# Four graph layers on one core: dense pass and layer 0 in one block, two products of layer 0 issued next to each other, and gathers eight groups ahead in layer 2

## The edit

- The dense pass and layer 0 become one block. Each engine's list of dense rounds takes up the first rounds of layer 0 as soon as its dense rounds run out (`then`), and goes on with the rest (`begun`). Most tiles of layer 0 now lie in tiles of the dense pass, and the first group of layer 0 waits for the last reader of each. Some results of layer 0 move to other PSUM banks.
- `EARLY` is 40 instead of 36: GpSimd gathers 40 groups before it starts on layer 0's own list, and 9 groups (36 tiles) within it, instead of 13 (52 tiles).
- In layer 0 the product with `wm1e` (32 rows, partitions 0 to 31) is issued ahead of the one with `wm1`, so that it follows the product with `wu1x[D:P]` (64 rows, partitions 64 to 127).
- In layer 2 GpSimd gathers group r and then adds the sums of group r - 8, not r - 4.

```diff
@@ constants @@
-EARLY = 36
+EARLY = 40
...
@@ rounds @@
-def rounds(eng, groups, skew, step, alone=0):
+def rounds(eng, groups, skew, step, alone=0, begun=0, then=None):
 
     first = max((skew + 3) // 2, (alone + 1) // 2) * 2
     last = groups // 2 * 2
-    for r in range(first):
+    for r in range(begun, first):
         step(Group(0, r))
     with eng.Fori(first // 2, last // 2) as pair:
         step(Group(pair, 0))
         step(Group(pair, 1))
     for r in range(last, groups + skew):
         step(Group(0, r))
+        if then is not None and r >= groups:
+            then(Group(0, r - groups))
...
@@ build @@
 
         prepare(nc, k)
-        dense(nc, k)
-        layer0(nc, k)
+        with ExitStack() as passes:
+            of_nodes = dense(nc, k, passes)
+            of_edges = layer0(nc, k, passes, of_nodes)
+            dense_and_layer0(nc, k, of_nodes, of_edges)
         layer1(nc, k)
...
@@ dense becomes five functions of the same steps, without a block of its own @@
-def dense(nc, k):
+def dense(nc, k, ctx):
...
+    own.sync, own.gpsimd, own.vector, own.scalar, own.tensor = sync, gpsimd, vector, scalar, tensor
+    own.x1_out, own.x2_out, own.ln0, own.ln1, own.added2 = x1_out, x2_out, ln0, ln1, added2
+    own.h0t_done, own.h1t_done, own.ut_done, own.t0_done = h0t_done, h1t_done, ut_done, t0_done
+    own.u1_done, own.u2_done, own.t1_done = u1_done, u2_done, t1_done
+    own.rows, own.cen0, own.cen1, own.res0, own.squares, own.h0t, own.ut = rows, cen0, cen1, res0, squares, h0t, ut
+    return own
...
+def first_of_all(g):
+
+    return isinstance(g.pair, int) and g.n == 0
@@ layer0: the same; its tiles lie in those of dense @@
-def layer0(nc, k):
+def layer0(nc, k, ctx, before):
...
+    attr = sb("l0_attr", [P, 2, TG, ED])
+    cen = before.rows[:, :, :, :].rearrange("p b (t s) d -> p b t s d", s=2)
+    squares = sb("l0_squares", [P, 3 * TG * D])
+    sq_in = squares[:, 0:2 * TG * D]
+    sq_up = squares[:, 2 * TG * D:]
+    stats = sb("l0_stats", [P, 3 * TG])
+    roots = sb("l0_roots", [P, 3 * TG])
+    inverse = sb("l0_inverse", [P, 3 * TG])
+    ht = before.cen0[:, :, :, :].rearrange("p b j d -> p b (j d)")
+    at = before.ut[0:ED, :, :]
+    hid = before.h0t
+    msg = sb("l0_msg", [H, 2, GS])
+    agg = before.res0[:, :, :, :].rearrange("p b j d -> p b (j d)")
+    ut = before.squares[:, 1].rearrange("p j d -> p (j d)")
+    x1 = before.cen1[:, 0, :, :].rearrange("p (b t) d -> p b t d", b=2)
+    h1 = before.cen1[:, 1, :, :].rearrange("p (b t) d -> p b t d", b=2)
+    h1t = sb("l0_h1t", [P, GS // 2])
+    zeros = sb("l0_zeros", [P, CLEAR, D + 1])
...
+        def late(r):
+
+            return min(LATE_TILES, r + 2 * min(r, 3))
+
+        def step(r):
+            for n in range(late(r.n), late(r.n + 1)):
+                gather_tile(pool, Group(0, EARLY + n // TG), n % TG, x_homes(k), k.x_gathered, k.pool_wait)
+            g = r - 3
+            if g.within(EG):
+                if first_of_all(g):
+                    for b in range(2):
+                        pool.wait_ge(before.x1_out[b], (DG + 1 - b) // 2 * 16)
+                scatter_group(pool, g, x1, ln1, g.n * 5 + 1, k.x1_table, k.last_idx,
+                              scattered, k.pool_wait)
...
@@ layer0, tensor @@
-                        pe.matmul(k.bank[4][:, :], k.wu1a[:, :], agg[:, g.buf, :], start=True, stop=False)
-                        pe.matmul(k.bank[4][:, :], k.wu1x[D:P, :], ht[D:P, g.buf, :], start=False, stop=True).then_inc(u1_done, 1)
-                        pe.matmul(k.bank[2][:, :], k.wm1[:, :], ht[:, g.buf, :], start=True, stop=False)
-                        pe.matmul(k.bank[2][:, :], k.wm1e[:, :], at[:, g.buf, :], start=False, stop=True).then_inc(m1_done, 1)
+            if g.within(EG):
+                pe.wait_ge(scanned, g.n + 1)
+                if first_of_all(g):
+                    pe.wait_ge(before.ln1, DG * 5)
+                if g.from_first():
+                    pe.wait_ge(ut_done, g.n)
+                pe.matmul(k.bank[3][:, :], k.wu1a[:, :], agg[:, g.buf, :], start=True, stop=False)
+                pe.matmul(k.bank[3][:, :], k.wu1x[D:P, :], ht[D:P, g.buf, :], start=False, stop=True).then_inc(u1_done, 1)
+            g = r - 1
+            if g.within(EG):
+                pe.wait_ge(at_done, g.n + 1)
+                if first_of_all(g):
+                    pe.wait_ge(before.ut_done, DG * 2)
+                if g.from_first():
+                    pe.wait_ge(hid_done, g.n)
+                pe.matmul(k.bank[4][:, :], k.wm1e[:, :], at[:, g.buf, :], start=True, stop=False)
+                pe.matmul(k.bank[4][:, :], k.wm1[:, :], ht[:, g.buf, :], start=False, stop=True).then_inc(m1_done, 1)
...
+def dense_and_layer0(nc, k, nodes, edges):
+
+    with nc.Block(no_gpsimd_drain=True) as block:
+        @block.sync
+        def _(sp):
+            begin = edges.sync(sp)
+            rounds(sp, DG, 5, nodes.sync(sp), then=begin)
+            rounds(sp, EG, 0, begin, alone=6, begun=5)
+            for b in range(2):
+                sp.wait_ge(nodes.x2_out[b], (DG + 1 - b) // 2 * 16)
+            sp.wait_ge(edges.cleared, EG * 16)
+
+        @block.gpsimd
+        def _(pool):
+            unrolled(EARLY, 0, nodes.gpsimd(pool))
+            unrolled(EG, 3, edges.gpsimd(pool))
+            for b in range(2):
+                pool.wait_ge(edges.scattered[b], (EG + 1 - b) // 2 * TG * 16)
+
+        @block.vector
+        def _(vec):
+            vec.memset(edges.zeros[:, :, :], 0.0).then_inc(edges.zeroed, 1)
+            begin = edges.vector(vec)
+            rounds(vec, DG, 4, nodes.vector(vec), then=begin)
+            rounds(vec, EG, 5, begin, begun=4)
+
+        @block.scalar
+        def _(act):
+            begin = edges.scalar(act)
+            rounds(act, DG, 4, nodes.scalar(act), then=begin)
+            rounds(act, EG, 4, begin, begun=4)
+
+        @block.tensor
+        def _(pe):
+            begin = edges.tensor(pe)
+            rounds(pe, DG, 4, nodes.tensor(pe), then=begin)
+            rounds(pe, EG, 4, begin, begun=4)
...
@@ layer2 @@
         PACK = 6 + 2 * TG
+        AHEAD = 8
...
-                    g = r - 4
+                    g = r - AHEAD
...
-                unrolled(EG, 4, step)
+                unrolled(EG, AHEAD, step)
```

More of the change, by code:

```diff
@@ L739, in back @@
     return EG - 1 - g.n
-def dense(nc, k):
[L748 to L805, removed]
-                sp.wait_ge(k.attr_copied, 32)
[L808 to L871, removed]
-                        scale_rows(vec, ln1, cen1[:, g1.buf], inverse[:, 1, :], cen1[:, g1.buf])
-                rounds(vec, DG, 4, step)
-            @block.scalar
-            def _(act):
-                def step(r):
-                    g = r - 1
-                    if g.within(DG):
-                        act.wait_ge(t0_done, g.n + 1)
-                        if g.from_first():
-                            act.wait_ge(u1_done, g.n * 2)
-                        act.activation(h0t[:, :], k.bank[0][:, 0:HALF], ACT.Copy).then_inc(h0t_done, 1)
-                    g = r - 3
-                    if g.within(DG):
-                        act.wait_ge(t1_done, g.n + 1)
-                        if g.from_first():
-                            act.wait_ge(self_done, g.n)
-                        act.activation(h1t[:, :], k.bank[2][:, 0:HALF], ACT.Copy).then_inc(h1t_done, 1)
-                    def relu(g, c):
-                        if g.within(DG):
-                            act.wait_ge(u1_done, g.n * 2 + c + 1)
-                            if g.from_first():
-                                act.wait_ge(u2_done, g.n)
-                            act.activation(ut[:, c, :], k.bank[4 + c][:, 0:HALF], ACT.Relu, bias=k.bu1[:, 0:1]).then_inc(ut_done, 1)
-                    g = r
-                    if g.within(DG):
-                        act.wait_ge(ln0, g.n * 5 + 2)
-                        act.activation(squares[:, 0], cen0[:, g.buf], ACT.Square, scale=0.125).then_inc(sq0_done, 1)
-                        act.wait_ge(ln0, g.n * 5 + 3)
-                        act.activation(roots[:, 0, :], roots[:, 0, :], ACT.Sqrt, bias=k.eps_col[0:NP, 0:1]).then_inc(rooted0, 1)
-                    relu(r - 1, 0)
-                    g = r - 2
-                    if g.within(DG):
-                        act.wait_ge(ln1, g.n * 5 + 3)
-                        act.activation(squares[:, 1], cen1[:, g.buf], ACT.Square, scale=0.125).then_inc(sq1_done, 1)
-                    relu(r - 1, 1)
-                    if g.within(DG):
-                        act.wait_ge(ln1, g.n * 5 + 4)
-                        act.activation(roots[:, 1, :], roots[:, 1, :], ACT.Sqrt, bias=k.eps_col[0:NP, 0:1]).then_inc(rooted1, 1)
-                rounds(act, DG, 4, step)
-            @block.tensor
-            def _(pe):
-                def turn(g, rows_in, to, done):
-                    for j in range(NG // 2):
-                        mm = pe.transpose(k.bank[to][:, j * NP:(j + 1) * NP],
```

(250 more changed lines are left out.)

494 lines of the change are left out of this document (239 added, 255 removed).

## What the kernel has to compute

```python
h = relu(layernorm(x))
# layer 0: message network over the edges, summed by dst, then an update network
hid  = relu(concat(h[src], h[dst], edge_attr) @ w_m1 + b_m1)
agg  = segment_sum(hid @ w_m2 + b_m2, dst)
x    = x + h + relu(concat(h, agg) @ w_u1 + b_u1) @ w_u2 + b_u2
# layer 1: a product per relation type, the mean over the in-degree, and a self product
h = relu(layernorm(x));  x = x + mean_by_dst(h[src] @ W[type]) + h @ self_weight + bias
# layer 2: attention, softmax over the edges of one src
h = relu(layernorm(x));  x = x + segment_sum(softmax_by_src(cos(h[src], h[dst])) * h[dst], src)
# layer 3: mean over dst, relu, layernorm with gamma and beta
h = relu(layernorm(x));  x = x + layernorm(relu(mean_by_dst(h[src] @ W.T + b))) * gamma + beta
```

## The kernel as it stood

| what | us |
|---|---|
| time, median of 3 runs (lowest, highest) | 2787.38 (2786.94, 2793.69) |
| the profiled execution: its own time | 2792.04 |
| the profiled execution: its span in the trace | 2790.3 |

### One profiled run, no edit

The page is one execution under the profiler, slowest core; times in us unless marked ns, Lnnn a source line. Parts: engine busy times, 40 slices in busy tenths (PEclk is TensorE's granted clock), DMA queues, the critical chain, the costliest instruction groups (busy, mean ns, idle before and its releaser), DMA issues. The chain is left out here.

```text
span 2790.3 us, 35971 instructions
## 1 busy us (share of the span) xinstructions
PE 1920.3 (69%) x8621; PEld 1169.1 (42%) x8621; DVE 2178.0 (78%) x4438; ACT 1141.5 (41%) x2999; POOL 2010.7 (72%) x1778
## 2 busy tenths in 40 slices
PE   3788776999998688888884777777774445666200
PEld 1566654444444222232223776676664222332100
DVE  3899996788886799999995888888885999788300
ACT  1455553555554666666661433333332112222100
POOL 1777773777775666666655888888886777788887
PEclk9988996999999899999995555555555555555555
DMA  5344442222221111111111333333333663122222
GB/s 181 113 127 127 127 130 81 55 59 66 62 63 42 43 42 42 43 44 44 45 39 32 49 44 49 45 45 48 44 49 71 238 231 110 19 9 12 14 15 15
DMA packets 186078, 189.40 MB, mean 68 GB/s; under 512 B 115076, under 2 KB 125182, under 8 KB 185746
## 3 DMA queue, kind: packets, MB, share of 16 engines
q1 hardware_dynamic: 85647, 136.28, 15.3%
q0 software_dynamic: 100352, 52.39, 14.2%
HBM read 114.55 MB, written 82.90 MB: 71 GB/s over the span
## 5 line engine op out<-in xcount | busy, mean ns | idle before, releaser
L1350 DVE SCALAR_TENSOR_TENSOR l_z<-l_types,relcol,bank 128x2048 f32<-128x2048 f32 x196 | 454.1, 2338 | 16.1 <-PE bank L1474 14.2
L1451 PE MATMUL bank<-l_z,l_wrel 128*64 128x512 f32 x1568 | 382.3, 609 | 94.6 <-DVE l_z L1350 91.6
L1748 PE MATMUL bank<-l_v,l_equal 128*128 128x65 f32 x1568 | 346.0, 419 | 48.2 <-DVE l_equal L1614 26.3
L1586 POOL DMA_INDIRECT sum_table<-l_sums,l_add_ring x196 | 310.3, 1583 | 83.3 <-issue 58.2
L1748 PEld LDWEIGHTS bank<-l_v,l_equal 128*128 128x128 f32 x1568 | 338.2, 332 | 66.0 <-issue 66.0
L697 POOL DMA_INDIRECT out_dram<-slots,last_idx x196 | 305.9, 1561 | 66.3 <-issue 64.1
L692 POOL DMA_INDIRECT slots<-in_x_dram,src_idx x196 | 208.7, 1065 | 153.7 <-issue 118.4
L697 POOL DMA_INDIRECT x_table<-slots,last_idx x196 | 194.8, 994 | 138.4 <-DVE slots L1381 86.6
L697 POOL DMA_INDIRECT x_table<-l_x,last_idx x196 | 202.7, 1034 | 82.4 <-issue 54.4
L692 POOL DMA_INDIRECT slots<-sum_table,src_back x196 | 204.6, 1044 | 66.7 <-issue 53.9
L692 POOL DMA_INDIRECT slots<-x_table,src_back x196 | 202.4, 1033 | 59.6 <-issue 49.2
(11 more groups left out here) (282 smaller groups left out, 4606.8 us busy)
## 6 DMA issues: line engine op xcount, KB each, us to landing
x_table<-res SPq DMA_DIRECT2D x96, 256.0 KB
sum_table<-l_zeros SPq DMA_DIRECT2D x49, 292.5 KB
l_types<-type_row SPq DMA_DIRECT2D x49, 256.0 KB, 3.2
l_key_row<-src_row SPq DMA_DIRECT2D x49, 256.0 KB, 3.8
l_node_sums<-sum_table SPq DMA_DIRECT2D x16, 780.0 KB, 6.2
rows<-in_x_dram SPq DMA_DIRECT2D x48, 256.0 KB
l_outs<-x_table SPq DMA_DIRECT2D x16, 768.0 KB, 8.4
out_dram<-l_outs SPq DMA_DIRECT2D x16, 768.0 KB, 4.0
```

Of the source, the lines that this page charges most:

```text
L1350: vec.scalar_tensor_tensor(out=z[:, n % 2], in0=types[:, g.buf], scalar=k.relcol[:, n * WIDE:n * WIDE + 1], in1=k.bank[g.buf][:, :].unsque ...
L1451: pe.matmul(k.bank[3 + g.buf][at:at + D, :], wrel[:, n, :], z[:, n // WIDE % 2, n % WIDE, :], start=n < 2, stop=n >= PAIRS - 2).then_inc(z ...
L1586: pool.indirect_dma_start(k.sum_table[:, :], bass.IndirectOffsetOnAxis(ap=add_ring[:, g.buf, t:t + 1], axis=0), sums[:, g.buf, t, :], None ...
L1748: mm = pe.matmul(k.bank[5 * g.buf][:, t * (D + 1):(t + 1) * (D + 1)], equal[:, u, t * P:(t + 1) * P], v[:, u, :], start=u == 0, stop=u == ...
```

## Forecast, written ahead of the run

The prediction took TensorE to bound layer 0 and GpSimd layer 2, with GpSimd and VectorE respectively close behind. About 20 us (dense pass and layer 0) plus 16 us (layer 2) gave 36 us: 2751 us, 8 in 10 between 2728 and 2774.

## Timing with the edit

Change in run time: +0.31%.

| kernel | median us (lowest, highest) | ratio to the kernel before, 95% interval |
|---|---|---|
| before, timed beside it | 2787.38 (2785.11, 2793.69) | 1 |
| changed | 2800.19 (2795.01, 2802.47) | 1.0031 (1.0017, 1.0046) |

The change makes the kernel 0.31% slower by the ratio, about 9 us, where 36 us of gain were forecast. The two medians lie 12.8 us apart (0.46%), at the upper end of the interval. The profiled execution of the changed kernel took 2795.01 us (span 2793.2 us), the fastest of its five. That of the kernel before took 2792.04 us, above its own median. So a difference of the two traces flatters the change by some microseconds.

The account below looks back on a forecast made before the run.

Parts of the forecast that it names:

- The two products of layer 0: Layer 0, TensorE: the 32-row product beside the 64-row one costs almost nothing, about 1.05 us less a group, about 27 us.
- GpSimd's round in layer 0: Layer 0: four scatters and one late tile take GpSimd 8.3 us, so about 30 rounds win only 0.27 us each.
- The seam between dense pass and layer 0: Where layer 0 begins: 16 tiles moved forward fill GpSimd's idle 35.2 us; first scatter some 5 us later, 7 us lost.
- the net 20 us: Dense pass and layer 0 together: about 27 us won in layer 0, less the loss at the seam, about 20 us.
- Layer 2: Layer 2, GpSimd full: four more groups gathered in 20.0 us of starting idle are worth 21 us, counted 16 for VectorE.
- the slower outcome: Products do not overlap; layer 2 is VectorE-bound, GpSimd's four added groups cost up to 32 us: about 2805 us, chance 0.03.

## Review

### Why the prediction was wrong

The prediction was 2751 us, 36 us under the kernel before; measured was 0.31% above it. It named TensorE as the limit of layer 0 and GpSimd as the limit close behind it and in layer 2. Its sum had 20 us for dense pass and layer 0 (27 us won in layer 0, 7 us lost where layer 0 begins) and 16 us for layer 2. In the traces 0.5 us were won in the first and 3.2 us lost in the second.

**The two products of layer 0 (27 us forecast, 0 measured).** This step failed first. The prediction took the pair of 64-row products of the dense pass, on partitions 0 to 63 and 64 to 127, as proof that any two products on different partitions overlap. In the changed kernel the 32-row product starts when the 64-row one ends, 1.05 us later, and a round takes 8.53 us, as before. Padded with zero rows to 64 rows, with nothing else changed, it starts 0.01 us after its neighbour, layer 0 ends 17 us earlier and the kernel falls from ratio 1.0031 to 0.9973. What made the difference here is the same row count on both; a pair of 32-row products was not tried. The Trainium skill says in "TensorEngine Tiling (Array Packing)", section Key Properties, that changing the tiling mode, and not just the tile, drains TensorE. The traces agree: no overlap for 32 rows after 64, full overlap for 64 beside 64.

**GpSimd's round in layer 0 (8 of the 27 us).** Even with the overlap layer 0 gives 17 us and not 27 us. The prediction put GpSimd's round with one late tile (a tile gathered within layer 0's own list) at 8.3 us, so that 0.27 us a round was to be won in 30 rounds. It took the durations of the DMA instructions as fixed. With 64 rows a scatter took 1122 ns where it took 1032 ns before, and the two gathers of a tile 2.22 us where they took 2.37 us. So the round takes 8.54 us, with gaps of 0.30 us only, and nothing is won in these rounds. Why the scatters take longer is not shown. In the other rounds the sum was right: 7.52 us were measured for the 7.6 us forecast.

**The seam between dense pass and layer 0 (7 us of loss forecast, none measured).** The prediction had the 16 tiles moved forward fill GpSimd's idle 35.2 us, and the first scatter come some 5 us later. It came 8.7 us later, at 502.1 us, yet layer 0 ended 0.5 us earlier than before. What the prediction did not price is what the earlier start of the other engines was worth, and what the moved tiles do to it. GpSimd's list is in order: the gathers in front of the first scatter delay it, while the row to be scattered is ready at 482.5 us. With two buffers the third update waits 8.77 us for it, and the 9.6 us that the joined block had won are gone. With 36 groups in front in the joined block (and layer 2 four ahead in both) the first scatter is at 479.4 us, GpSimd stands idle for 21.5 us, and the kernel takes 2780.2 us instead of 2792.4 us: 12 us better with the idle time than without it.

With the overlap at work, layer 0 ends 17.6 us earlier than in the kernel before, close to the net 20 us. That is luck in part: 8 us too much for the rounds with late tiles and 7 us too much loss at the seam nearly cancel.

**Layer 2 (16 us forecast, a loss of about 4 us).** The prediction took each group gathered early as worth its whole issue time, 5.3 us, and read 20.0 us of idle time as lying at the start; 14.4 us lie there, and the rest before the last adds. A round in which GpSimd gathers and adds takes 12.99 us. One in which it only adds takes 11.4 us (the four more at the end took 45.4 us), where the forecast needed 7.6 us; so four groups win 6 us and not 21 us. Such a round has a wait ahead of the adds: about 2.5 to 2.8 us in five of the last eight, and 4.15 to 5.35 us in three where the sums are not ready, 27.4 us together. The sums have two buffers, so the compute can't run further than that ahead of the adds and goes at GpSimd's pace, whatever has been gathered; in the steady rounds VectorE waits 38 times for the landing of adds, though only 20.0 us in all. The 6 us are lost again at the start, where the first add stands behind nine groups of gathers instead of five (45.7 us after the first gather, 39.3 us before). The 40 rounds between take 0.07 us more each, 3 us together. The kernel before with this part alone takes 2795.96 us, ratio 1.0022. With four buffers for the sums layer 2 is 14.5 us shorter than in the changed kernel, half of it in the waits at the end (20.1 us instead of 27.4 us) and half in rounds with shorter adds, and 11.3 us shorter than before.

Both parts of the slower outcome had been named in the prediction, the products that do not overlap and the longer tail of adds, at a chance of 3%. It made VectorE the limit of the steady rounds there; the traces show GpSimd.

**The main cause of the measured outcome** is that no part of the change brings a gain, and one costs. The product of 32 rows does not overlap with the one of 64 rows (0 us won, where padding to 64 rows wins 17 us in layer 0). The 40 groups in front cancel what the joined block wins (12 us worse than 36 groups). Eight ahead in layer 2 loses 0.13% to 0.22%, some 4 to 6 us.

**What stays open.** With layer 2 put back the changed kernel is still slower than the kernel before by 0.18% (0.08% to 0.27%), while its trace ends layer 0 2.4 us earlier and shows no stage that is 5 us longer; only layer 3 is 2.5 us longer there, and no part of the change touches it. Executions of one kernel differ by up to 13 us, and each trace is one of them, so a difference of this size can't be placed in a stage. Why the adds take longer and the gathers less with eight ahead was not separated either. It shows with and without the joined block (adds 1656 and 1658 ns), and with four buffers an add takes 1605 ns. And 64 rows with 36 groups in front was not run: with 64 rows and 40 groups in front the third update waits 29.29 us for the first scatter, so there is more to win, but how much is not shown, as GpSimd then has 52 tiles to gather within layer 0.

### What to carry to other kernels

An engine's idle time is worth filling only with work that does not stand ahead of something already ready: here, in an in-order list with two buffers, a prefetch that delayed the first store cost the lead of everything behind it. A deeper prefetch brought nothing here while the rings of buffers behind it stayed two deep; ask where the idle time will turn up next. Work taken out of a round is worth what the round gets shorter by, and rounds without that work may already stand in the trace. Before two small products are put side by side, look for a pair of exactly their shapes that overlaps in a trace, and pad the smaller to the row count of the larger if there is none.

### What the runs showed of the hardware

A 32-row product of 512 columns in float32 (two passes) takes 1.05 us, as long as the 64-row and the 128-row one beside it. Padded to 64 rows it adds 0.01 us beside a 64-row one on the other partitions (the pair takes 1.06 us). The weights of both then load 0.01 us apart, with 0.76 us of idle time before the first alone; when the row counts differ, 0.76 us stand before each.

With the overlap the granted clock from 500 to 800 us was 0.94 instead of 0.99, with TensorE busy for 251.88 us instead of 275.67 us; the run was faster all the same.
